# Side products, rows and banks of a two-block transformer in a new order; second sequence's projection and norms inside the first feed-forward

## The diff under test

`NORM` and `DONE` say in which order the norms and the residuals of the phases come; phase 4's norm now stands ahead of phase 3's. In the first feed-forward the first sequence's units all come first; then come the second sequence's output projection, phase 4's norm, transposes, queries, keys and values, then the second sequence's norm, and then its units with the leading maxima between them. `nat_h(1)` puts the second sequence's attention output into a tile of its own, and `group_at` gives the last group a place of its own in `oT`. The feed-forward's residual moves from VectorE to GpSimd. Inside attention `maxima_rows` and the side products move to other steps. In the trees the next pair's work comes one tree earlier and the sends move from ScalarE's queue to SyncE's.

```diff
+        NORM = {0: 0, 1: 1, 2: 2, 4: 3, 3: 4, 5: 5, 6: 6, 7: 7}
+        DONE = {0: 0, 2: 1, 1: 2, 3: 3, 4: 4, 5: 5, 6: 6, 7: 7}
-        T_BANK = {0: (7, 6), 1: (7, 7), 2: (7, 7), 3: (1, 7), 4: (6, 7), 5: (7, 7), 6: (7, 7), 7: (7, 6)}
-        Q_BANK = {0: (6, 7), 1: (7, 7), 4: (6, 7), 5: (7, 7)}
+        T_BANK = {0: (7, 6), 1: (6, 7), 2: (1, 7), 3: (6, 7), 4: (0, 1), 5: (6, 7), 6: (1, 7), 7: (7, 6)}
+        Q_BANK = {0: (6, 7, 6, 7), 1: (7, 7, 7, 7), 4: (0, 1, 6, 7), 5: (7, 7, 7, 7)}
+        V_BANK = {0: (6, 7), 1: (7, 7), 4: (0, 1), 5: (7, 7)}
-        A_BANK = {0: (7, 7), 1: (0, 1), 4: (7, 7), 5: (7, 6)}
-        P_BANK = {0: (7, 7), 1: (7, 0), 4: (7, 7), 5: (7, 6)}
+        A_BANK = {0: (7, 0), 1: (0, 1), 4: (7, 0), 5: (7, 6)}
+        P_BANK = {0: (1, 0), 1: (7, 6), 4: (1, 0), 5: (7, 6)}
...
 GpSimd
+            def ffn_residual(b, q):
+                for half in range(2):
+                    pool.wait_ge(scl_mul, (b * PAIR + q) * 2 + (half + 1))
+                    nc.gpsimd.tensor_tensor(halves(q)[:, half, :], scaled[:, half, :], halves(q)[:, half, :], ALU.add).then_inc(x_upd, 1)
...
 VectorE, attention_even
                     maxima(*ahead, (0, 1))
+                    if s == 0 and l:
+                        stats_after(b, 3, 0)
+                        stats_after(b, 3, 1)
+                    if s == 1 and l:
+                        normalise(b, 5)
                     if s in (2, 3):
                         hT_low(b, nxt, s - 2)
...
                     maxima(*ahead, (2, 3))
+                    if s == 0 and l:
+                        moments(b, 5)
...
 TensorE, attention_even
                     pair_of_tiles(b, ph, n, ahead, s, 0)
-                    if s == 2:
-                        hT_read(b, nxt, 0)
-                        maxima_rows(n, 1)
-                    if s == 6:
-                        pe.wait_ge(v_sb, (n + 1) * 2 + 1)
-                        maxima_rows(n, 2)
...
                     pair_of_tiles(b, ph, n, ahead, s, 1)
                     if s == 1:
+                        maxima_rows(n, 1)
                         transposed(b, nxt, 0)
...
                     if s == 5:
                         pe.wait_ge(qk_sb, (n + 1) * 4 + 2)
-                        v_unit(n + 1, nxt, 0)
+                        maxima_rows(n, 2)
                     if s == 6:
                         pe.wait_ge(mrow_sb, n * NG + 3)
+                        v_unit(n + 1, nxt, 0, 0)
+                    if s == 7:
+                        v_unit(n + 1, nxt, 0, 1)
+                    if s == 8:
+                        pe.wait_ge(v_sb, (n + 1) * 2 + 1)
                         v_unit(n + 1, nxt, 1)
...
 TensorE, first feed-forward (after c = 0 to 4, which change little)
+                for c in range(5, M0):
+                    hidden(b, c)
+                    project(b, c - 2)
+                project(b, 6)
+                project(b, 7)
                 pe.wait_ge(attn_sb, n1 * T + T)
                 attn_T(n1, 1, 0)
                 attn_T(n1, 1, 1)
-                hidden(b, 5)
-                project(b, 3)
                 pe.wait_ge(aT_hi, n1 * KD + KD)
                 pe.wait_ge(aT_lo, n1 * KD + KD)
                 projected(n1, 1, 0)
                 projected(n1, 1, 1)
-                hidden(b, 6)
...
-                project(b, 7)
-                transposed(b, 3, 0)
-                transposed(b, 3, 1)
-                hT_read(b, 3, 1)
-                hidden(b, 8)
-                hidden(b, 9)
-                hidden(b, 10)
-                pe.wait_ge(scl_mul, b * (2 * PAIR) + 2)
-                project(b, 8)
-                hidden(b, 11)
-                project(b, 9)
                 transposed(b, 4, 0)
                 transposed(b, 4, 1)
+                hT_read(b, 4, 0)
                 hT_read(b, 4, 1)
                 qk_unit(n2, 4, 0)
                 qk_unit(n2, 4, 1)
+                transposed(b, 3, 0)
+                transposed(b, 3, 1)
                 pe.wait_ge(qk_sb, n2 * 4 + 1)
                 v_unit(n2, 4, 0)
                 pe.wait_ge(qk_sb, n2 * 4 + 2)
                 v_unit(n2, 4, 1)
+                hT_read(b, 3, 0)
+                qk_unit(n2, 4, 2)
+                hT_read(b, 3, 1)
+                qk_unit(n2, 4, 3)
+                hidden(b, 8)
+                hidden(b, 9)
+                hidden(b, 10)
+                project(b, 8)
+                pe.wait_ge(v_sb, n2 * 2 + 2)
+                lead_tiles(n2, 2, 0)
+                hidden(b, 11)
+                lead_tiles(n2, 2, 1)
+                project(b, 9)
+                lead_tiles(n2, 2, 2)
...
+                lead_tiles(n2, 2, 11)
                 project(b, 15)
-                for e in range(2, LEAD):
-                    for tt in range(T):
-                        maxima(n2, 2, e, tt)
-                    if e == 4:
-                        pe.wait_ge(qk_sb, n2 * 4 + 4)
-                        maxima_rows(n2, 0)
+                pe.wait_ge(qk_sb, n2 * 4 + 4)
+                maxima_rows(n2, 0)
+                lead_tiles(n2, 2, 12)
+                lead_tiles(n2, 2, 13)
...
 TensorE, end of the trees
-                lead_tiles(8)
-                tree_sum(b, TREES - 1)
-                for i in range(9, 2 * LEAD):
-                    lead_tiles(i)
-                    if i == 10:
-                        pe.wait_ge(masked_sb, b * (2 * TREES) + 2 * TREES)
-                        maxima_rows(n4, 0)
+                lead_tiles(n4, 0, 11)
+                pe.wait_ge(masked_sb, b * (2 * TREES) + 2 * TREES)
+                maxima_rows(n4, 0)
+                tree_sum(b, TREES - 1)
+                lead_tiles(n4, 0, 12)
+                lead_tiles(n4, 0, 13)
                 pe.wait_ge(x_upd, (b + 1) * (2 * PHASES))
```

More of the change, by code:

```diff
@@ L261, in _, with stack_up @@
                              t["krows"].bitcast(F16).rearrange("r (a s) -> r a s", a=H)).then_inc(krows_in, 16)
[L263 to L271, removed]
+            def stack_up(n, ai, c):
+                hf, (dst, slots) = c // 2, ((qst, QPART), (kst, KPART))[c % 2]
+                for part in (HI, LO):
+                    sp.wait_ge((qk_hi, qk_lo)[part], n * 4 + (c + 1))
+                    for s in range(SLOTS):
+                        if slots[s] == part:
+                            for half in range(2):
+                                sp.dma_start(dst[half * HALF + s * HD:half * HALF + (s + 1) * HD, ai % 2, hf * G:(hf + 1) * G, :],
+                                             parts[half * HALF:(half + 1) * HALF, part, c, :]).then_inc(stack[hf], 16)
             def rows_up(n, ai, g):
@@ L277, in rows_up, with send, replace @@
                                  nrow[half * (ROWS // 2):(half + 1) * (ROWS // 2), g % 2, :]).then_inc(mstack[g % 2], 16)
-            stack_up(0, 0, 0)
-            stack_up(0, 0, 1)
+            def send(b, q):
+                sp.wait_ge(x_upd, (b * PHASES + 6 + q) * 2 + 2)
+                sp.dma_start(out[bass.ds(b * PAIR + q, 1)].rearrange("o (t p) d -> p (o t) d", p=P),
+                             xs[q].rearrange("p a (b d) -> p (a b) d", b=2)).then_inc(y_out[q], 16)
+            def replace(b, q):
+                sp.wait_ge(ln_h, b * (PHASES * T) + (7 + q) * T)
+                sp.dma_start(xs[q], halves(q)).then_inc(x_kept[q], 16)
+                sp.wait_ge(x_kept[q], b * 16 + 16)
+                load(q, (b + 1) % PAIRS)
+            for c in range(4):
+                stack_up(0, 0, c)
             rows_up(0, 0, 0)
@@ L284, in _ @@
                     n = b * NATT + ai
-                    rows_up(n, ai, 1)
                     if ai % 2 == 0:
[L287 to L294, removed]
+                        rows_up(n, ai, 1)
                         stack_up(n + 1, ai + 1, 0)
                         stack_up(n + 1, ai + 1, 1)
+                        rows_up(n, ai, 2)
+                        rows_up(n, ai, 3)
+                        stack_up(n + 1, ai + 1, 2)
+                        stack_up(n + 1, ai + 1, 3)
                         rows_up(n + 1, ai + 1, 0)
[L298 to L307, removed]
+                    else:
+                        for g in range(1, NG):
+                            rows_up(n, ai, g)
+                    if ai == 1:
+                        for c in range(4):
+                            stack_up(n + 1, ai + 1, c)
+                        rows_up(n + 1, ai + 1, 0)
+                sp.wait_ge(pv_step, b * (NATT * H) + NATT * H)
+                replace(b, 0)
+                replace(b, 1)
+                n4 = (b + 1) * NATT
+                stack_up(n4, 0, 0)
+                stack_up(n4, 0, 1)
+                send(b, 0)
+                stack_up(n4, 0, 2)
+                stack_up(n4, 0, 3)
+                rows_up(n4, 0, 0)
+                send(b, 1)
+            for q in range(PAIR):
+                sp.wait_ge(y_out[q], 16 * PAIRS + 16)
             for q in range(PAIR):
@@ L351, in square_low @@
```

(133 more changed lines are left out.)

322 lines of the change are left out of this document (159 added, 163 removed).

## The program it belongs to

```python
def _L0_attn_ref(x, w_q, w_k, w_v, w_o):          # 16 heads of 16, two key blocks of 256
    q, k, v = ((x @ w).reshape(b, s, 16, 16).transpose(0, 2, 1, 3) for w in (w_q, w_k, w_v))
    for k_blk, v_blk in blocks(k, v, 256):
        s_blk = einsum('bhqd,bhkd->bhqk', q, k_blk) * scale
        e = exp(s_blk - max(s_blk, axis=-1, keepdims=True))   # each block's own maximum
        num = num + einsum('bhqk,bhkd->bhqd', e, v_blk)
        den = den + sum(e, axis=-1, keepdims=True)
    return (num / den) @ w_o                       # heads put side by side first
def _L0_ffn_ref(x, fast_b, w_fc, w_proj, u, v, gate):
    h = bitlinear(x, w_fc) + gate * (x @ v.T @ fast_b.T @ u.T)
    r = maximum(h, 0.0)
    return bitlinear(r * r, w_proj)                # 256 -> 1024 -> 256, ternary weights
def _L1_attn_ref(x, qkv_w, qkv_b, out_w, out_b):   # ordinary softmax attention with biases
    ...
def _L1_ffn_ref(x, W_in, b_in, W_out):             # 8 binary trees of depth 7, 255 nodes each
    logits = x @ W_in.T + b_in
    masked = silu(logits) * on_path(logits > 0)    # nodes on the path that the decisions take
    return masked @ W_out.T
x = x + _L0_attn_ref(_layernorm(x), ...)
x = x + _L0_ffn_ref(_layernorm(x), ...)
x = x + _L1_attn_ref(_layernorm(x), ...)
x = x + _L1_ffn_ref(_layernorm(x), ...)
```

## Baseline

| | before |
|---|---|
| median of three runs | 3680.61 us |
| profiled execution, own time | 3678.47 us |
| its span | 3676.6 us |
| mean granted TensorE clock | 0.914 |
| TensorE busy | 3089.0 us, 84% |
| VectorE busy | 2319.5 us, 63% |
| ScalarE busy | 1945.2 us, 53% |
| GpSimd busy | 885.4 us, 24% |

### Its profile

How to read it: one execution, slowest core, us unless ns; L and a number is a source line. 1 busy time by engine, 2 the same in 40 slices (tenths; PEclk the granted TensorE clock), 3 DMA queues, 4 the chain that set the end, 5 groups by cost and what they waited for, 6 DMA issues and landing times.

```text
span 3676.6 us, 58730 instructions
## 1 busy us (share of the span) xinstructions
PE 3089.0 (84%) x19068; PEld 1381.1 (38%) x19068; DVE 2319.5 (63%) x4191; ACT 1945.2 (53%) x2573; POOL 885.4 (24%) x1184
## 2 busy tenths in 40 slices
PE   1488898878988789788998889887898878988899
PEld 0124254232633326242452425424263332623245
DVE  0775756666576666757667575666756666676666
ACT  0273654637455464655647465473655637455563
POOL 0013132131321314122231312213132131412213
PEclk9599898979989899898999989898998979989899
DMA  3000001000100001001010000100010000100101
GB/s 110 20 20 18 20 30 34 11 18 20 40 32 2 28 21 36 26 4 34 13 42 20 18 20 24 36 15 18 20 38 33 3 27 11 47 26 2 36 14 41
DMA packets 95781, 94.49 MB, mean 26 GB/s; under 512 B 16185, under 2 KB 92761, under 8 KB 95465
## 3 DMA queue, kind: packets, MB, share of 16 engines
q1 hardware_dynamic: 87029, 82.18, 6.6%
q10 hardware_dynamic: 8448, 8.39, 0.6%
HBM read 18.66 MB, written 8.39 MB: 7 GB/s over the span
## 4 chain that ended last, share of the span: by engine, by line
issue 45%; PE 34%; POOL 9%; DVE 7%; SPq 2%; ACT 2%; DMA 1%; POOLq 0%; DVEq 0%; ACTq 0%
PE ps L957 11%; PE ps L1187 6%; PE ps L1016 5%; PE ps L994 4%; DVE nmax L727 3%; PE ps L963 2%; POOL probs L347 2%; SPq L249 2%; DVE h L705 2%; POOL parts L326 2%; POOL probs L378 1%; PE ps L1162 1%; PE ps L1005 1%; PE ps L970 1%; PE ps L1178 1%
## 5 line engine op out<-in xcount | busy, mean ns | idle before, releaser
L481 ACT ACTIVATE probs<-ps 128x1024 f32<-128x1024 f32 x1024 | 1042.8, 1026 | 422.9 <-PE ps L1005 418.9
L994 PE MATMUL ps<-kst,qst 48*128 48x512 f16 x2076 | 803.9, 436 | 268.3 <-DVE nmax L727 111.7
L724 DVE TENSOR_REDUCE nmax<-ps 128x2 f32<-128x512 f32 x1052 | 667.2, 685 | 276.9 <-PE ps L994 270.7
L727 DVE TENSOR_REDUCE nmax<-ps 128x1 f32<-128x512 f32 x1024 | 648.9, 685 | 231.9 <-PE ps L994 224.2
L1005 PE MATMUL ps<-qst,kst 54*128 54x512 f16 x2048 | 723.6, 417 | 4.0 <-ACT probs L481 4.0
L1016 PE MATMUL ps<-probs,vn 128*32 128x512 f32 x4096 | 557.7, 614 | 0.0
L994 PEld LDWEIGHTS ps<-kst,qst 48*128 48x128 f16 x2076 | 160.5, 95 | 1007.5 <-DVE nmax L727 459.4
L378 POOL TENSOR_TENSOR probs<-probs 127x512 f16<-127x512 f32 (+1 forms) x256 | 292.8, 1165 | 571.6 <-ACT probs L624 571.6
L957 PE MATMUL ps<-hT,win 128*127 128x512 f16 (+1 forms) x1536 | 357.5, 383 | 10.8 <-ACT probs L481 10.2
L1187 PE MATMUL ps<-wout,probs 127*128 127x256 f16 (+1 forms) x3072 | 357.2, 273 | 0.0
L624 ACT ACTIVATE probs<-probs 127x512 f16<-127x512 f32 (+1 forms) x256 | 161.3, 630 | 310.5 <-DVE probs L913 305.6
(11 more groups left out here) (112 smaller groups left out, 3290.8 us busy)
## 6 DMA issues: line engine op xcount, KB each, us to landing
qst<-parts SPq DMA_DIRECT2D x396, 64.0 KB, 2.6
kst<-parts SPq DMA_DIRECT2D x396, 64.0 KB, 2.6
x<-in_x SPq DMA_DIRECT2D x18, 512.0 KB, 4.7
probs<-x SPq DMA_DIRECT2D x16, 512.0 KB, 3.0
out<-probs ACTq DMA_DIRECT2D x16, 512.0 KB, 3.2
qst<-nrow SPq DMA_DIRECT2D x258, 12.0 KB
qst<-in_winT SPq DMA_DIRECT2D x1, 2040.0 KB
oT<-in_wfcT SPq DMA_DIRECT2D x1, 1024.0 KB
```

What stands on the lines that cost most here:

```text
L481: nc.scalar.activation(probs[:, g % 2, 2 * hf:2 * hf + 2, s % G, :], ps[:, 2 + 2 * hf:4 + 2 * hf, :], ACT.Exp).then_inc(exp_rd, 1)
L724: nc.vector.tensor_reduce(nmax[:, u, 2 * tt + half, :, slot], bank[tt % 2].rearrange("p (a s) -> p a s", s=BLK), AX.X, ALU.max, negate=Tru ...
L727: nc.vector.tensor_reduce(nmax[:, u, 2 * tt + half, 0, slot:slot + 1], bank[tt % 2], AX.X, ALU.max, negate=True).then_inc(max_rd, 1)
L994: mm(bank[tt % 2], qst[lo:hi, ai % 2, e // 2, tt * P:(tt + 1) * P], kst[lo:hi, ai % 2, e // 2, :], start=True, stop=True).then_inc(max_ps, 1)
```

## Measured

Faster: a run takes 5.2% less time than it did.

The changed kernel takes 3485.27 us (median of four runs, 3482.42 to 3487.57) beside 3676.65 us for the kernel before on the same chips: a ratio of 0.9477, 95% interval 0.9459 to 0.9496. The profiled execution has a span of 3484.4 us.

What follows compares the result with a forecast made beforehand. VectorE's maxima were taken to pace attention and VectorE to limit the first feed-forward's end. Feed-forward 5, attention 5, loop's turn 3 and clock 3 sum to 16 us a turn, about 130 us: 3550 us, range 3450 to 3660.

Steps and rivals of the forecast that it cites:

- the attention term: Attention phases: maximum rows and side products no longer stand directly behind a VectorE result; 5 us a turn from 27.7 and 24.1 us.
- The first feed-forward: First feed-forward, with its tail and the handoff to the next attention: savings less what is given back, net 5 us a turn.
- Behind the last product of the squares: End of the first feed-forward: only a few reductions and the scaling remain, about 6 us of 19.5, saving 13 us a turn.
- The maxima inside: First feed-forward: 16 more maxima matmuls inside a TensorE-bound stretch, costing 4 us.
- The new serial handoff: Mid feed-forward: projection, norm, transposes and keys in series, about 3 us of new waiting.
- The norm moved into the next attention's head: Next attention's first two steps: the second sequence's statistics and normalisation, 3.6 us of VectorE, estimated.
- The waits for squares: Waits for squares, 31.6 us over the run for GpSimd's alone, should halve: 2 us or more a turn.
- The loop's turn: Where the loop turns (44.0 us in 7 waits): fewer maxima and the residual come last, the turn itself stays; 3 us.
- The clock: TensorE's granted clock falls later or less: 3 us a turn, called uncertain.
- The way to a slower kernel: Mid feed-forward handoff drops the clock for 20 us (10 us a turn), GpSimd delays squares, VectorE holds attention's head: 3730 us; slower 0.12.

## Review

### Why the prediction held in direction and range, and which term was too small

The prediction said 3550 us, 130 us less; the kernel takes 3485 us, 191 us less, inside the forecast range of 3450 to 3660.

**The main cause is the new order inside the attention phases.** Put back alone, it made the changed kernel 103 us slower (3588.7 us); made alone on the kernel before, it saved 101 us (3579.3 us). It is more than half of the 191. The maximum rows' transpose shares bank 7 with the side products. In the old order TensorE came to it right after such a product and had to stand until VectorE had read the bank: for the transposed norm (27.7 us over the run), for the attention output (24.1), for the values (14.7) and for the output projection (5.2). TensorE's program order is fixed, so the scores and maxima behind the wait stood too. With one of these waits (27.8 us over the run) taken away by another bank and nothing else changed, the kernel with the old attention order became 26 us faster: this wait was paid almost in full. With the new order alone TensorE's idle time fell by 99 us, from 587.6 to 488.6, and its busy time stayed (3089.0 and 3091.3 us).

The Trainium skill has both halves of this: "PSUM — Partial Sum Buffer", section "PSUM bank collisions raise a hardware error", asks that engines be kept apart by semaphores per bank and quadrant and not per address, and "TensorE: Matmul & The Clock Gate", section "The mechanism", says that matmuls start and end in program order. The traces agree with the second: the rows started only when VectorE's read was over, 1.73 us after TensorE had come to them in one such place of the kernel before, and the scores of the next step started behind them. No run here leaves a semaphore out, so none tests the first.

**The step that missed** is the attention term. The prediction took 5 us a turn from two waits of the rows, 51.8 us over the run. Measured with the attention order alone it is 12.7 us a turn (101 / 8). Two things were left out of the count. First, the waits of the rows were more than two: with the one for the values (14.7 us) and three small ones they came to 74.8 us, of which 2.2 were left with the new order, 9.1 us a turn, and they were discounted where they should have been taken whole. Second, the maxima's own waits for VectorE fell too, from 187.7 to 159.4 us, 3.5 us a turn. Together 12.6 us. The 7.7 us a turn above the forecast are 61 us over the run, as much as the whole forecast fell short. The rest of the change gave 94 us (3579.3 to 3485.3), 11.7 a turn, where 11 were forecast for the feed-forward, the loop's turn and the clock together. Why the maxima wait less, whether by the missing stops or by the side units cut in halves and spread, no run separates.

**The first feed-forward** was forecast at 5 us a turn net (its terms give 4.4). Against the kernel with the attention order alone, the complete change shortens this stage by 9.5 us and lengthens the next attention by 1.7: 7.8 us. Its parts came out as follows.

- Behind the last product of the squares 13 us were to be saved. From there to the first scores it is 5.0 us where it was 19.5: 14.5 us. The leading maxima account for 10.7, since with them put back alone the distance was 15.7 us. The other 3.8 are about what VectorE's residual, statistics and normalisation took there in the kernel before (1.28, 1.40 and 1.37 us); no run moves these alone.
- The maxima inside were to cost 4 us. Put back alone, the leading maxima made the whole kernel 51 us slower, 6.4 a turn, so 4.3 of their 10.7 us are given back.
- The new serial handoff was to cost 3 us. The waits for norms and transposes in this stage rose from 25.5 to 43.8 us over the run, 2.3 a turn. What the clock takes behind them is said below.
- The norm moved into the next attention's head was priced at 3.6 us. The second attention became 1.7 us longer beside the kernel with the new attention order alone, and 3.1 longer in the otherwise changed kernel with the old attention order than before the change (113.7 and 110.6): too dear by 0.5 to 1.9 us.
- The waits for squares fell from 31.6 to 21.1 us on GpSimd and from 28.1 to 13.4 on VectorE, 3.2 us a turn where 2 was the least expected. The part on GpSimd comes with the leading maxima: with them put back it is 33.2 us.

**The loop's turn** was forecast at 3 us. The trees are 4.2 us shorter a turn and the wait at the turn fell from 44.0 to 28.3 us in seven times, 2.2 us each: about right.

**The clock** was given 3 us a turn with a doubt. The mean granted clock rose from 0.914 to 0.937, which is 632 us at half clock before and 439 after (twice the span times what is missing to 1.00). How much time that is worth stays open. The attention order alone raised the clock by 0.005 only and left TensorE's busy time as it was, so the clock is not the main cause. The rest of the change, from 3579 to 3485 us, took the clock from 0.919 to 0.937; there TensorE's idle time fell by 61.7 us and the busy time of the same 19068 matmuls by 33.8, and the clock can show directly in the second only. The run meant to measure it, idle matmuls in the tail of the kernel before, did not keep the clock up (0.60 and 0.50 in the tail) and was 24 us slower.

The Trainium skill, "TensorE: Matmul & The Clock Gate", section "Terms", puts the penalty at the throttled time times one less the ratio; by that rule 193 us less at half clock would be worth up to 97 us, an estimate. The traces bear it out only in part: for the attention order alone, 52 us less at half clock, the rule gives 26 us, and the busy time did not fall at all.

**The way to a slower kernel** came true in part: the clock did fall in the handoff, and the dense products behind it paid for it. The six query products took 2.72 us there and 1.46 us later in the same stage, the key products 2.34 and 1.46, and in a second fall one hidden unit 2.74 and 1.47: together 3.4 us in the turn that was read, where 10 were feared. The granted clock was 0.66 over those 10 us, 1.00 in the next 10 and 0.83 in the 10 after, so it did not stay down for 20 us. GpSimd did not delay the squares, whose waits fell.

### What to carry to other kernels

Where one engine feeds two others in a fixed order, add up every wait that stands in its stream, small groups too, and take them at full length unless another engine is shown to be the limit in that very stretch. A shared accumulator bank makes such waits: either give the small, urgent product a bank of its own for that step or put it half a step after the last reader. The first was run alone here (26 us faster for a wait of 28), the second only as a part of the new order. Work that another engine paces costs least where the first engine waits for a third one anyway, and most behind the last dense product.

### What the runs showed of the hardware

- Idle matmuls do not hold the clock if the wait itself stays: with one 512-column matmul behind each maxima tile the granted clock still fell to 0.60 and 0.50 in two neighbouring 10 us stretches, behind an idle time of 2.18 us, and an idle matmul took 0.61 us there where the shortest took 0.39.
- GpSimd adds two 128 x 512 fp32 tiles in 1264 ns (median of 32), where VectorE took 685 ns in the kernel before. In the trace of the changed kernel nobody waits for it; no run moves this addition alone.
- A fall of the granted clock need not last: after idle times of 1.67, 2.07 and 1.50 us within 11 us it was 0.66 over one 10 us stretch and 1.00 in the next, with dense products behind, and six 512-column products took 2.72 us in the first and 1.46 in the second; at the head of the next attention, where TensorE works with pauses, it was 0.50 over a whole 10 us stretch and 0.75 over the next.
